# The shared expert's down product and addition inside the last sixteen items of a mixture-of-experts stage

**Trace summary.** One profiled execution on the slowest core, in us unless ns is written; L12 is line 12 of the kernel. 1 busy time (PEld: TensorE's weight loads), 2 busy tenths in 40 slices (PEclk: granted clock), 3 DMA queues, 4 the chain that ended last, 5 costly groups with the idle time before them and its releaser, 6 DMA issues.

```text
span 398.1 us, 8574 instructions
## 1 busy us (share of the span) xinstructions
PE 353.0 (89%) x2884; PEld 267.6 (67%) x2885; DVE 226.4 (57%) x618; ACT 183.7 (46%) x364; POOL 176.2 (44%) x191
## 2 busy tenths in 40 slices
PE   2358896989998999899899999999999999999966
PEld 2356462334547565699799988887878779999522
DVE  3601332222558465688588988764445457764675
ACT  9313054121534317355356655555556556679200
POOL 0777750040000001356466766556757656775300
PEclk9999998999999999899899999999999999999999
DMA  7897656079961931169889999999989972326994
GB/s 234 272 328 245 200 184 244 20 216 423 417 199 24 410 126 39 56 207 322 276 300 336 334 340 314 324 320 332 341 294 326 314 285 82 86 79 185 342 399 180
DMA packets 34992, 99.05 MB, mean 249 GB/s; under 512 B 9449, under 2 KB 9577, under 8 KB 34810
## 3 DMA queue, kind: packets, MB, share of 16 engines
q1 hardware_dynamic: 21978, 77.47, 55.0%
q0 software_dynamic: 12960, 20.89, 16.2%
HBM read 97.61 MB, written 17.01 MB: 288 GB/s over the span
## 4 chain that ended last, share of the span: by engine, by line
PE 33%; DMA 17%; issue 5%; DVE 3%; POOL 2%; ACT 1%; POOLq 0%; DVEq 0%
PE bank L1203 19%; DMA gathered<-tokens,idx 12%; PE bank L1210 6%; PE bank L1182 4%; DMA rows<-eo,idx 3%; DMA places<-rows 2%; PE bank L1156 1%; DVE dn_lo L1513 1%; PE bank L1626 1%; POOL rows L1172 1%; POOL gathered L1167 1%; PE bank L1597 1%; DVE hid L1503 0%; ACT sil L1576 0%; DVE hid_hi L1506 0%
## 5 line engine op out<-in xcount | busy, mean ns | idle before, releaser
L1203 PE MATMUL bank<-slotT,places 128*128 128x112 f32 x1008 | 127.6, 281 | 0.0
L1167 POOL DMA_INDIRECT gathered<-tokens,idx x65 | 65.2, 1003 | 127.0 <-DVE idx L1163 100.4
L1203 PEld LDWEIGHTS bank<-slotT,places 128*128 128x128 f32 x1008 | 120.0, 195 | 0.0
L1172 POOL DMA_INDIRECT rows<-eo,idx x65 | 71.1, 1094 | 26.7 <-issue 17.9
L1503 DVE TENSOR_TENSOR hid<-sil,bank 128x112 f32<-128x112 f32 x65 | 17.6, 271 | 60.8 <-ACT sil L1576 58.7
L1581 ACT ACTIVATE eo<-bank 112x512 f32<-112x512 f32 x65 | 38.9, 598 | 28.0 <-PE bank L1210 28.0
L1182 PEld LDWEIGHTS bank<-ident,gathered 112*128 112x128 f32 x260 | 29.1, 142 | 23.4 <-DMA gathered<-tokens,idx 16.1
L1182 PE MATMUL bank<-ident,gathered 112*128 112x112 f32 x260 | 37.2, 266 | 7.3 <-DMA gathered<-tokens,idx 6.3
L1513 DVE TENSOR_TENSOR dn_lo<-places,dn_hi 128x512 fp32r<-128x512 f32 x63 | 43.1, 685 | 0.0
L1576 ACT ACTIVATE sil<-bank 128x112 f32<-128x112 f32 x65 | 17.2, 264 | 51.7 <-PE bank L1203 51.7
L1586 ACT ACTIVATE slotT<-bank 128x448 f32<-128x448 f32 x65 | 35.1, 540 | 11.1 <-PE bank L1182 10.7
(11 more groups left out here) (235 smaller groups left out, 487.8 us busy)
## 6 DMA issues: line engine op xcount, KB each, us to landing
places<-in_w_expert SPq DMA_DIRECT2D x63, 768.0 KB, 7.7
places<-rows SPq DMA_DIRECT2D x7, 1024.0 KB, 9.8
cbuf<-in_ctx_both SPq DMA_DIRECT2D x16, 256.0 KB
places<-in_ctx_both SPq DMA_DIRECT2D x16, 256.0 KB, 3.8
places<-in_w_qkv SPq DMA_DIRECT2D x1, 2048.0 KB, 8.3
last<-in_w_expert SPq DMA_DIRECT2D x2, 768.0 KB, 12.7
gathered<-tokens,idx POOLq DMA_INDIRECT x65, 6.7
rows<-eo,idx POOLq DMA_INDIRECT x65, 7.2
```

Source lines behind the costliest of these rows:

```text
L1167: return nc.gpsimd.indirect_dma_start(gathered[0:slots, b], None, tokens, bass.IndirectOffsetOnAxis(ap=idx[0:slots, u, 0:1], axis=0), boun ...
L1172: return nc.gpsimd.indirect_dma_start(rows, bass.IndirectOffsetOnAxis(ap=idx[0:slots, u, 1:2], axis=0), eo[0:slots, b], None, bounds_check ...
L1203: ins = nc.tensor.matmul(bank[:, 2 + b, half * SL:(half + 1) * SL], gate_w(w, half, k), slotT[:, b, k], start=(k == 0), stop=(k == KD - 1))
```

**Old kernel.**

| | us |
|---|---|
| median of 3 runs | 400.48 |
| the profiled execution's own time | 399.79 |
| its span in the trace | 398.1 |
| PE busy | 353.0 (89%) |
| DVE busy | 226.4 (57%) |
| ACT busy | 183.7 (46%) |
| POOL busy | 176.2 (44%) |
| PE busy between 332 and 364 us of the span | 32.00 of 32 |
| mean share of the DMA engines, 332 to 348 us and 364 to 380 us | 0.30 and 0.95 |

**Computes.**

```python
shared = (silu(h @ shared_gate_w.T) * (h @ shared_up_w.T)) @ shared_down_w.T
shared = sigmoid(h @ shared_expert_gate_w.T) * shared
probs = softmax(h @ router_w.T)                    # 64 experts, the best 8 of each token
for wgu, wd, w_e in experts:                       # hidden size 128
    g, u = split(h @ wgu.T, 2)
    acc += ((silu(g) * u) @ wd.T) * w_e
x = x + acc + shared
```

**Change tried.** Each shared down tile moves from behind the last step to the end of PE's steps 1, 4, 7 and 10 of the last group (items 49, 52, 55, 58). All four use bank 6, so that each tile waits for the addition of the one before. DVE adds each tile at the end of the step that follows. The waits that stood around the four products go, and PE's rank sums, which also use bank 6, wait for all four additions.

```diff
-            SH_BANK = (2, 3, 4, 5)
+            SH_BANK = 6
+            SH_STEPS = (1, 4, 7, 10)
@@ add_shared(t), DVE
-                        nc.vector.scalar_tensor_tensor(out=xt[:, t], in0=bank[:, SH_BANK[t]], scalar=sgate[:, t:t + 1],
+                        nc.vector.scalar_tensor_tensor(out=xt[:, t], in0=bank[:, SH_BANK], scalar=sgate[:, t:t + 1],
@@ step(q, m), DVE
                         if ending(q) and 0 <= m < TOP + 2:
                             weight_part(m)
+                        if ending(q) and m - 1 in SH_STEPS:
+                            add_shared(SH_STEPS.index(m - 1))
 
                     groups(vec, step)
                     vec.wait_ge(w_step, WEIGHTS)
-                    for t in range(NT):
-                        add_shared(t)
@@ shared_down(t), PE
                         pe.wait_ge(sh_hid, 1)
-                        nc.tensor.matmul(bank[:, SH_BANK[t]], shid[:, t * P:(t + 1) * P], down_w(wsh_sb),
+                        at_least(pe, sh_added, t)
+                        nc.tensor.matmul(bank[:, SH_BANK], shid[:, t * P:(t + 1) * P], down_w(wsh_sb),
                                          start=True, stop=True).then_inc(sh_out, 1)
@@ step(q, m), PE
+                        if ending(q) and m in SH_STEPS:
+                            shared_down(SH_STEPS.index(m))
 
                     groups(pe, step)
-                    pe.wait_ge(hid_ready, 3 * PIPED)
-                    shared_down(0)
-                    shared_down(1)
-                    pe.wait_ge(eo_ready, PIPED)
-                    shared_down(2)
-                    shared_down(3)
+                    pe.wait_ge(sh_added, NT)
```

**Forecast.** The prediction took TensorE to bound the last sixteen items, with DMA setting the end behind them. Its terms summed to +2.7 to +3.6 us, giving a forecast of 403.6 us, with a range of 402.4 to 404.7.

**After the run.** Run time went up by 0.93%.

| | before | after |
|---|---|---|
| median of 19 runs each, us | 399.41 | 402.62 |
| lowest and highest, us | 394.96, 404.10 | 399.07, 406.44 |
| ratio after / before, 95% interval | | 1.0093 (1.0066 to 1.0120) |

The kernel became slower by about 399.41 x 0.0093 = 3.7 us (2.6 to 4.8 by the interval). Runs of either kernel scatter over 7 to 9 us, so single executions are compared here by distances inside the trace, not by their ends. The medians above are of all executions, while the ratio leaves out those more than 1.5% above the fastest of their kernel, so that the two can differ (the medians lie 3.2 us apart). The profiled execution of the changed kernel took 405.90 us, near the upper end of its runs; where its end matters, a second profile of the same kernel (400.75 us) stands beside it.

The account below looks back on a forecast made before the run.

Parts of the forecast that it names:

- its sum: Whole kernel: the delays from the tiles in the last sixteen items add up to +2.7 to +3.6 us.
- TensorE is the bound where the tiles go: Last sixteen items: TensorE waits once, for 0.5 us; a step takes 2.88 us, all matmuls, so anything added delays the following steps.
- A tile costs 0.90 us, four of them 3.59: Inside the last group's steps: each shared down product takes about 0.90 us of TensorE, the four together 3.59 us.
- The reads of the ranks start about 2.7 us later, behind three tiles: Rank reads, starting at 362.56 us before: released by stores following the steps, with three tiles ahead, so about 2.7 us later.
- Taking the products away behind the last item gains about nothing: Behind the last item: the four products, 3.59 us, run beside scatter and rank reads; removing them uncovers only DMA waiting.
- The delay of the fourth tile, beside the first rank reads, may be absorbed: Between first rank reads and last item, which ends 3.6 us later: the last scatter may meet a shorter DMA backlog.
- DVE's additions fit: Last group's steps: DVE had idle time in each, and its results are needed only after the next item's gate and up products.
- The other side: slack in TensorE's steps, or DMA absorbs all: Steps or DMA backlog behind them hide the delay, leaving about 400.3 us; chances 0.03 faster, 0.05 within 0.3%.

**Why the prediction was right.**

The measured cause: the kernel became 3.7 us slower (2.6 to 4.8) because the last sixteen items are bound by TensorE, and the shared expert's four down products, called tiles here, were put there. One tile costs 0.87 us of TensorE's time, and the stretch from the down product of item 49 to that of item 64, with three tiles in it, grew from 41.22 to 43.78 us. With the same tiles 16 items earlier, where TensorE waits for gathered tokens, that stretch is 41.19 us and the kernel as fast as before (ratio 0.9999, 0.9964 to 1.0035).

The forecast of 403.6 us stood on 400.48 us, the median of three executions; 19 gave 399.41 us. So 402.62 us lies near the lower end of the forecast's range (402.4 to 404.7), while the measured difference of 3.7 us lies just above its sum, 2.7 to 3.6 us.

- *TensorE is the bound where the tiles go.* Right. A step has 2.87 us of matmuls before and after; TensorE's one wait for another engine in the stretch is the last item's 0.5 us in both.
- *A tile costs 0.90 us, four of them 3.59.* Slightly high for the tile itself: 0.87 us, so about 3.5 us. With every product computed twice, the same stretch held six of them and was 5.35 us longer than before, 5.19 of it theirs. The first tile, ahead of that stretch, is less clear. From the down product of item 48 to that of item 49 the four profiles with one tile there (the changed kernel twice, once with idle products behind the last item and once without the additions) took 5.17 to 6.02 us, the three without one 3.12 to 3.48 us, and the one with two products 4.83 us. In the four TensorE also waits there 0.25 to 1.11 us for gathered tokens, ahead of the tile. The sum had no term for that, the change alters nothing ahead of it, and whether it belongs to the change stays open.
- *The reads of the ranks start about 2.7 us later, behind three tiles.* Later, but the size was not shown. Counted from item 49's down product, with two of the three tiles still to come (1.7 us), the first read started after 32.4 to 34.4 us in the four profiles with one tile a step, and after 31.6 to 31.9 us in the three without tiles in the last items.
- *Taking the products away behind the last item gains about nothing.* Not slower and not much faster: leaving products and additions out of the kernel before altogether gave 399.29 us against 399.77 (ratio 0.9972, 0.9931 to 1.0013). A small gain is possible. From the start of the last down product to the end of the span the two profiled kernels with products there took 26.18 us (before) and 26.07 us (the changed one with four idle products put back), the six without them 24.20 to 25.40 us. Those are single executions, and nothing was run to settle that 1 us.
- *The delay of the fourth tile, beside the first rank reads, may be absorbed.* Open, with little sign of it. The tile delays the last item like the others. With products behind the last item, the distance to the end is 26.07 us with the fourth tile and 26.18 without, so only 0.1 us came back between these two single executions.
- *DVE's additions fit.* Right: without them the stretch is 43.78 us, as with them. The margin is small in the earlier of these steps: an addition takes 0.74 us, and the kernel before lists only 0.4 to 0.6 us of idle time on DVE in them (1.2 to 1.5 us in the later ones).
- *The other side: slack in TensorE's steps, or DMA absorbs all.* Neither came: the three tiles lengthened their stretch one for one, and the kernel lost 3.7 us (2.6 to 4.8), against the 2.7 to 3.6 us of the sum.

So the mechanism held, but that the total came out near the sum may in part be luck. Beyond the tile's 0.87 us the first tile's step was 0.8 to 2.0 us longer in the profiles, and the place behind the last item 0.7 to 2.0 us shorter; neither is in the sum, and they go opposite ways.

What the forecast did not foresee is the clock behind the last item. With the products gone, TensorE stands idle for 3.45 us before the second set of sums in the 400.75 us execution, its granted clock falls to 0.50, and the set takes 5.14 instead of 3.70 us. In a single execution this can reach the end: in the one of 405.90 us, 24 sums on the ending chain took 13.53 us and not 11.1. It is not the main cause of the loss: the kernel before without the products had the half clock in its profile too and was not slower over its runs, and the changed kernel with idle products in that place kept a clock of 1.00 in its profile and stayed at 402.74 us. What it adds on average the runs do not resolve: on the same chip the medians are 402.36 us with the empty tail and 402.74 us with the filled one.

**What to carry to other kernels.**

Work that is late but nearly hidden is not made cheaper by starting it earlier: behind the last item the four products ran beside DMA transfers that set the end, and inside the steps they ran on the engine that did. Before moving work, look up which wait ends last at the place it leaves and at the place it goes to; here the engine was waiting for gathered tokens only sixteen items earlier, and with the tiles there the kernel was as fast as before (within 1.4 us), though in its one profile those sixteen items took 1.5 us longer. Where runs scatter by more than the effect, measure a distance inside the trace between two instructions of the busy engine, over a stretch in which it waits for nothing: it repeated within 0.04 us here, while the times scattered by 8 us.

**What the runs showed of the hardware.**

TensorE's granted clock fell to its lower level (0.50, that is 1.2 of 2.4 GHz) in the rank sums of the changed kernel. In the 400.75 us execution it had been idle for 3.45 us, waiting for a rank to be read; in the 405.90 us one for 3.59 us, and there the clock stood at 0.50 from 388 to 392 us. It did not fall in two executions where the longest idle times were 3.08 us (the tiles sixteen items earlier) and 3.07 us (the tail filled with idle products), but it did after shorter ones: 2.70 us with every product computed twice and 2.91 us with the additions left out (0.50 from 388 to 390 and from 384 to 386 us).

```profile
387.58 5.11 PE L1630 MATMUL bank<-places,xT 128*128 128x512 f32 x8 [2.70 <-DMA places<-rows]
...
383.89 5.26 PE L1623 MATMUL bank<-places,xT 128*128 128x512 f32 x8 [2.91 <-DMA places<-rows]
```

It fell too in the kernel before without the shared expert, after idle times of 2.79 and 2.23 us around one set of sums:

```profile
378.02 3.70 PE L1622 MATMUL bank<-places,xT 128*128 128x512 f32 x8 [2.79 <-DMA places<-rows]
383.95 8.82 PE L1622 MATMUL bank<-places,xT 128*128 128x512 f32 x16 [2.23 <-DMA places<-rows]
```

The last sixteen matmuls there take 8.82 us, not 2 x 3.70. So the length of one idle time alone did not tell in these runs whether the clock fell. The Trainium skill's page "TensorE: Matmul & The Clock Gate", section "HAM oscillation — how this bites in real kernels", describes waits for DMA between groups of matmuls after which the next group starts at the lower clock; the trace agrees where the clock fell (5.14 us instead of 3.70 for the set after the wait).
